# Three parts of the target scores summed by TensorE in PSUM and copied by ScalarE

## The edit

TensorE multiplies the one-hot matrix with each of the three parts in turn and lets PSUM accumulate them, so that 64 columns hold the finished scores instead of 192 with the parts. ScalarE copies them into SBUF, after the exponentials of batch j+1. The parts are stored one after the other instead of interleaved. The value of batch j+2 is formed after VectorE's sixth addition instead of after its fifth, in the eight-head loop alone.

```diff
@@ -939,6 +939,13 @@
                                 act.wait_ge(dst_scores, n)
                             nc.scalar.activation(hotT[:, :, :], apartT[:, :, :], ACT.Relu, bias=ones[:, 0:1], scale=-1.0).then_inc(hotT_ready, 1)
 
+                        def keep_dst(n):
+
+                            act.wait_ge(dst_scores, n + 1)
+                            if later(n):
+                                act.wait_ge(sums_ready, n)
+                            nc.scalar.copy(at_dst[:, :], banks[:, 7, 0:GH]).then_inc(logit_ready, 1)
+
                         def own_logit(n):
 
                             act.wait_ge(logit_ready, n + 1)
@@ -979,9 +986,11 @@
                         if many:
                             one_hotT(0, 0)
                             one_hotT(1, 1)
+                            keep_dst(0)
                             own_logit(0)
                         exponent(0, 0)
                         if many:
+                            keep_dst(1)
                             one_hotT(2, 0)
                         rescaling(0)
 
@@ -999,6 +1008,8 @@
                                 node.act_own(act, last, load_ranked(ACT_ENGINE, last))
                             if inside(j + 1):
                                 exponent(j + 1, (r + 1) % RING)
+                            if many and inside(j + 2):
+                                keep_dst(j + 2)
                             if many and inside(j + 3):
                                 one_hotT(j + 3, (r + 3) % 2)
                             if even and last is not None:
@@ -1035,8 +1046,10 @@
                                 pe.wait_ge(hotT_ready, n + 1)
                                 pe.sem_inc(carriers, 1)
                             for q in range(first, end):
-                                last = nc.tensor.matmul(banks[:, 7, q * PART_W:(q + 1) * PART_W], hotT[:, q, :],
-                                                        score_parts[:, bass.ds(blocks[q], 1), :].squeeze(1), start=True, stop=True)
+                                for c in range(3):
+                                    last = nc.tensor.matmul(banks[:, 7, q * HEADS:(q + 1) * HEADS], hotT[:, q, :],
+                                                            score_parts[:, bass.ds(blocks[q], 1), c * HEADS:(c + 1) * HEADS].squeeze(1),
+                                                            start=(c == 0), stop=(c == 2))
                             if end == G:
                                 last.then_inc(dst_scores, 1)
 
@@ -1150,7 +1163,7 @@
 
                         def split_scores():
 
-                            part = [score_parts[:, :, c:PART_W:3] for c in range(3)]
+                            part = [score_parts[:, :, c * HEADS:(c + 1) * HEADS] for c in range(3)]
                             v.tensor_copy(part[0], scores[:, :, :]).then_inc(split_steps, 1)
                             dve.wait_ge(split_steps, 1)
                             v.tensor_tensor(scores[:, :, :], scores[:, :, :], part[0], ALU.subtract).then_inc(split_steps, 1)
@@ -1160,10 +1173,6 @@
                             v.tensor_tensor(scores[:, :, :], scores[:, :, :], part[1], ALU.subtract).then_inc(split_steps, 1)
                             dve.wait_ge(split_steps, 4)
                             v.tensor_copy(part[2], scores[:, :, :]).then_inc(parts_ready, 1)
-
-                        def keep_dst(n):
-                            dve.wait_ge(dst_scores, n + 1)
-                            v.tensor_reduce(at_dst[:, :], banks[:, 7, 0:G * PART_W].rearrange("p (g c) -> p g c", c=3), AX_X, ALU.add).then_inc(logit_ready, 1)
 
                         def value(n, u):
 
@@ -1286,7 +1295,6 @@
                             dve.wait_ge(cutoff_picked, 1)
                             v.tensor_copy(cutoff[:, :].rearrange("p (h k) -> p h k", h=2), banks[:, 2:4, 0:HALF]).then_inc(cutoff_kept, 1)
                             v.memset(rows[:, RING - 2:RING, :, ACC_W - 1:ACC_W], 1.0)
-                            keep_dst(0)
                         value(0, 0)
                         tile_maxima(0, 0)
                         all_maxima(0, 0)
@@ -1296,8 +1304,6 @@
                         if many:
                             leak(0, 0)
                         powers(0, 0)
-                        if many:
-                            keep_dst(1)
                         value(1, 1)
                         if many:
                             weigh(0, 0, 0)
@@ -1341,18 +1347,18 @@
                             add(3)
                             if more:
                                 powers(j + 1, un)
-                            if many and still:
-                                keep_dst(j + 2)
                             if k is not None and not even:
                                 node.dve_guess(dve, k)
                             add(4)
-                            if still:
+                            if not many and still:
                                 value(j + 2, (r + 2) % RING)
                             if last is not None and not even:
                                 node.dve_row(dve, last, b_last)
                             add(5)
                             if k is not None and not even:
                                 node.dve_refine(dve, k, 0)
+                            if many and still:
+                                value(j + 2, (r + 2) % RING)
                             if many and more:
                                 weigh(j + 1, un, 0)
                             add(6)
```

## The computation

```python
s = jnp.einsum('nhc,nhc->nh', Qh, Kh) / jnp.sqrt(jnp.float32(HEAD_DIM))
alpha = jax.nn.leaky_relu(s[src] + s[dst], NEG_SLOPE)
m = jax.ops.segment_max(alpha, dst, num_segments=N)
e = jnp.exp(alpha - m[dst])
denom = jax.ops.segment_sum(e, dst, num_segments=N)
a = e / denom[dst]
msg = Vh[src] * a[:, :, None]
attn = jax.ops.segment_sum(msg, dst, num_segments=N).reshape(N, D_MODEL)
```

## Baseline

| | before |
|---|---|
| time, median of 3 | 5639.42 us (5638.65 to 5645.7) |
| the profiled execution's own time | 5647.3 us |
| its span | 5645.5 us |
| TensorE busy (matmul) | 3936.9 us, 70% |
| VectorE busy | 3353.4 us, 59% |
| ScalarE busy | 2027.0 us, 36% |
| GpSimd busy | 3210.8 us, 57% |
| of 200 us within the eight-head loop (900 to 1100 us): TensorE, VectorE, ScalarE, GpSimd | 148.69, 152.92, 116.18, 129.99 us |
| TensorE's granted clock in that stretch | 0.70 of full speed |

### One profiled run, no edit

One profiled execution on the slowest core, in us unless ns is written; L12 is line 12 of the kernel. 1 busy time (PEld: TensorE's weight loads), 2 busy tenths in 40 slices (PEclk: granted clock), 3 DMA queues, 4 the chain that ended last, 5 costly groups with the idle time before them and its releaser, 6 DMA issues. The chain is left out here.

```text
span 5645.5 us, 67940 instructions
## 1 busy us (share of the span) xinstructions
PE 3936.9 (70%) x13730; PEld 2608.2 (46%) x13730; DVE 3353.4 (59%) x9609; ACT 2027.0 (36%) x5849; POOL 3210.8 (57%) x3433
## 2 busy tenths in 40 slices
PE   8667777777898477666676477776777466666566
PEld 5345545444655355555555355544555233333333
DVE  7577777777825466656666366666666344444434
ACT  2455555555544122222222355555556100000000
POOL 1466666666100666666665466666666466666665
PEclk9776676777899666767767666677666666666666
DMA  3344444444200444444443233333333233333332
GB/s 107 91 118 118 117 116 118 118 118 114 75 6 23 109 109 105 104 101 106 104 104 87 73 93 95 97 95 96 95 96 96 65 95 98 98 97 98 98 98 81
DMA packets 346051, 540.75 MB, mean 96 GB/s; under 512 B 75816, under 2 KB 237899, under 8 KB 345675
## 3 DMA queue, kind: packets, MB, share of 16 engines
q0 software_dynamic: 146432, 386.15, 25.4%
q1 hardware_dynamic: 191755, 142.86, 9.4%
q10 hardware_dynamic: 7488, 7.72, 0.4%
HBM read 506.37 MB, written 30.07 MB: 95 GB/s over the span
## 5 line engine op out<-in xcount | busy, mean ns | idle before, releaser
L747 POOL DMA_INDIRECT e_rows<-table,src_idx x2496 | 2364.1, 947 | 1663.9 <-issue 586.9
L811 DVE TENSOR_TENSOR acc<-acc,banks 128x273 f32 (+3 forms) x3328 | 1298.3, 390 | 1339.6 <-PE banks L799 555.6
L799 PE MATMUL banks<-e_rows,e_hot 128*128 128x128 f32 (+1 forms) x3328 | 1152.4, 473 | 716.8 <-issue 432.4
L799 PEld LDWEIGHTS banks<-e_rows,e_hot 128*128 128x128 f32 x3328 | 713.5, 261 | 1155.2 <-issue 699.8
L747 POOL DMA_INDIRECT edge_rows<-table,src_idx x832 | 796.5, 957 | 451.5 <-PE banks L799 199.9
L799 PE MATMUL banks<-edge_rows,e_hot 128*128 128x273 f32 x1664 | 766.4, 585 | 18.2 <-DVE edge_rows L1257 8.5
L799 PE MATMUL banks<-e_rows,e_weighted_hot 128*128 128x257 f32 x1664 | 697.1, 559 | 18.8 <-issue 9.8
L926 ACT ACTIVATE e_apart<-const,dst_loc 128x128 bf16<-128x128 f32 x1664 | 505.7, 388 | 15.9 <-PEq L527 9.0
L799 PEld LDWEIGHTS banks<-e_rows,e_weighted_hot 128*128 128x128 f32 x1664 | 404.3, 270 | 105.8 <-issue 31.9
L799 PEld LDWEIGHTS banks<-edge_rows,e_hot 128*128 128x128 f32 x1664 | 378.3, 266 | 89.4 <-issue 25.0
L1051 PE MATMUL banks<-reach,const 64*128 64x16 f32 x416 | 100.0, 316 | 291.6 <-issue 161.3
(11 more groups left out here) (314 smaller groups left out, 5206.5 us busy)
## 6 DMA issues: line engine op xcount, KB each, us to landing
e_edge_in<-in_edge_attr SPq DMA_DIRECT2D x832, 80.0 KB
e_rows<-table,src_idx POOLq DMA_INDIRECT x2496
e_node_rows<-node_line SPq DMA_DIRECT2D x104, 256.0 KB
edge_rows<-table,src_idx POOLq DMA_INDIRECT x832
table<-n_row SPq DMA_DIRECT2D x49, 132.0 KB, 1.7
table<-fn_row ACTq DMA_DIRECT2D x49, 129.0 KB
X<-in_x SPq DMA_DIRECT2D x1, 6272.0 KB
values<-table SPq DMA_DIRECT2D x49, 128.0 KB, 2.0
```

Of the source, the lines that this page charges most:

```text
L747: nc.gpsimd.indirect_dma_start(out=rows[:, u, q, 0:width], out_offset=None, in_=table, in_offset=bass.IndirectOffsetOnAxis(ap=at, axis=0)) ...
L799: nc.tensor.matmul(banks[:, 2 + q % turn, 0:width], onehot, rows, start=True, stop=True).then_inc(summed_tile, 1)
L811: nc.vector.tensor_tensor(at, at, banks[:, 2 + q % turn, 0:width], ALU.add).then_inc(added, 1)
```

## A guess before measuring

VectorE, nearly gapless but idling once a batch for ScalarE's exponential, and both engines' order set the period. Minus 0.26, plus about 0.2 (ScalarE), plus about 0.2 (TensorE): about 0.15 us a batch, 16 us over 104; 5655 us, range 5605 to 5705.

## On the chip

Change in run time: +0.61%.

| | before | after |
|---|---|---|
| time, median of 8 runs | 5638.13 us (5635.62 to 5645.7) | 5674.18 us (5665.61 to 5682.11) |
| ratio | | 1.0061, interval 1.005 to 1.0072 |
| profiled execution: span | 5645.5 us | 5672.8 us |
| its start to the first rescaling of the eight-head loop | 246.31 us | 253.60 us |
| first to last rescaling of that loop (103 periods) | 1222.6 us | 1244.7 us |

The change made the kernel 36 us slower. In the profiled pair 22.1 us of 27.3 arose inside the loop, 0.21 us a batch (22.1 / 103); 7.3 us arose ahead of it, and the rest of the kernel moved by 2.1 us only. (The other 9 us of the 36 are spread between executions: the profiled one of the kernel before took 5647.3 us, 9 us above that kernel's median.)

What follows compares the result with a forecast made beforehand.

Steps and rivals of the forecast that it cites:

- TensorE's products: Eight-head edge loop: sixteen more small products, at most 0.12 us each; about 0.2 us a batch of delay not absorbed by idle time.
- the 0.2: TensorE's term in the forecast sum: about 0.2 us a batch of its delay that idle time does not absorb.
- the sixth addition waiting for its sums: Sixth tile, behind ten added products: sums end some 0.6 us later than before, so VectorE waits again.
- ScalarE's chain: ScalarE's new copy between exponential and one-hot lengthens the path to the scale, about 0.2 us a batch.
- VectorE's saving: Reduction gone from between VectorE's additions: 0.26 us a batch, at most 27 us in all.
- The value one addition later: Value moved behind VectorE's sixth addition: it and TensorE's transpose behind it come later; no separate size given.

## Afterwards

### Why the prediction was right in direction and too small in size

The forecast was 5655 us in a range of 5605 to 5705, slower by 0.3%; measured were 5674.18 us, slower by 0.61% (interval 0.5 to 0.72%), 36 us instead of 16.

**Main cause.** The slowdown comes from the sixteen additional small products that TensorE makes in each of the 104 batches. With these alone, the reduction on VectorE replaced by a copy and nothing moved, the kernel took 1.0063 times the kernel before (the whole change: 1.0061); the changed kernel without them took 1.0 times. Together with the eight there were, they lengthened TensorE's stretches for the target scores from 0.99 to 1.68 us a batch. The cost does not grow in proportion: with each product made twice, 24 more a batch, the whole kernel took 1.0073 times the kernel before. And with two wide products that nobody reads instead, half as much additional time for TensorE, it took 1.0005 times the kernel before. Whether the small products cost by their number, their time or the granted clock stays open.

**TensorE's products: right cause, nearly the right sum, from parts that were off.** The forecast had at most 0.12 us for a product, half of that likelier, so about 1 us a batch, of which 0.2 us would not be absorbed by idle time; this share was not worked out. One product took 0.026 us at the lower clock level, 0.043 us on the mean with the longer groups (0.69 / 16), and the sums ahead of the sixth addition began 0.26 us later (0.87 - 0.61) and not 0.6. The loop with these products alone, and a copy for VectorE's reduction, was 25.5 us longer (1248.1 - 1222.6), 0.25 us a batch, so that the 0.2 came close in part by luck. The forecast also named the place, the sixth addition waiting for its sums: it waited 0.86 us in the batch shown, and waits for sums rose from 37.1 to 131.8 us. But the place is not the cause: with all products moved ahead of the maxima's transpose those waits fell to 2.1 us, a wait of 170.4 us arose at the maxima, and the kernel was slower still, 1.0084.

**ScalarE's chain: not seen.** The forecast added 0.2 us a batch because the new copy stands between the exponentials and the one-hot that leads to the scale. The copy takes 0.19 us, but VectorE's wait for the scale did not grow, it fell from 110.7 to 17.5 us, and to 47.7 us with the copy and the later value but no additional products, where the time was 1.0 times the kernel before. The copy is waited for elsewhere: with the value put back ahead of the sixth addition, VectorE waited 88.4 us for it.

**VectorE's saving: not there.** The forecast took 0.26 us a batch off. VectorE's busy time did fall (900.84 to 876.90 us in 1180), but without the additional products the kernel still gained nothing. VectorE had been idle for 279 of 1180 us (110.7 of them ahead of the rescaling, in 59 of some 99 batches, where the forecast read a wait in every one), so that its busy time was not the limit, as the forecast itself said; it subtracted 0.26 us all the same. The run without the additional products holds both this term and ScalarE's, minus 0.26 and plus 0.2, and shows that their sum is near nothing, as it is in the forecast; that each is nothing by itself is argued from the waits. That the two nearly cancel is why the forecast came out on the right side.

**What was missing.** In the sum stood +0.15 us a batch, 16 us; the profiled loop grew by 0.21, 22 us. A part of the rest is outside the loop: the profiled execution reached its first rescaling 7.3 us later (253.60 against 246.31 us). This part is not explained: the changed kernel with the value put back, whose opening is written alike, reached it at 246.12 us, and the one without the additional products at 226.55. Nor was it foreseen that where fifteen small products follow each other, the later ones can start 0.124 us apart instead of 0.026: 22 of 97 such groups did, together 14 us longer than 22 median ones. How much of the loss this makes was not tried. Not foreseen either was that TensorE's granted clock in the loop would fall, from 0.71 to 0.59, with which the unchanged tile sums were busy 91.5 us longer. How much of the loss goes through the clock stays open: two wide products, 448 columns, added to the change raised it to 0.64 and the ratio was 1.0058; 896 columns raised it to 0.66, the ratio 1.0082.

**The value one addition later: no cause.** The changed kernel with the value put back to its old place took 1.0052 times the kernel before (1.0035 to 1.0069), not to be told from the change.

### What to carry to other kernels

Before a sum of parts is moved from a reduction into PSUM accumulation, count the products it adds: here one product of 24 columns costs about as much as one of 8 (five took 0.61 us either way at the lower clock level), so three for one triples their number for nothing, and VectorE, 76% busy in the loop, gave up 0.26 us a batch for 0.69 us on TensorE, which was 73% busy there. Where two engines hand work to each other several times a batch, an idle gap ahead of one handover is not simply room to fill: 24 small products put into it appeared as a wait at the next, while two wide products ahead of the small ones, 0.32 us a batch, passed unnoticed. And where an engine waits once a round for others, shortening it may bring nothing; ask first for whom it would then wait.

### What the runs showed of the hardware

- Small bf16 products with a weight load each followed each other at 0.025 to 0.026 us both at the lower and at the higher clock level (six more in 0.15 us, ten more in 0.26 us). All 11 groups of fifteen that began at the higher level, and 11 of 86 at the lower, changed to 0.124 us from some product on, at an unchanged granted clock; with 24 in a row 43 of 95 groups did, all 43 that began at the higher level (there the clock fell during many of them). A group of five products of 24 columns with a wide one of 320 took 0.88 us at the lower and 0.47 us at the higher level.
- TensorE's granted clock in the loop moved with the kind of its work: 0.71 before, 0.59 with sixteen more small products, 0.58 with forty more, 0.66 with eight products of 8 columns instead of 24 (and ScalarE's copy), 0.73 with two wide products added to the kernel before (one profiled execution each). More busy time did not go with a higher clock.
- 448 columns a batch in two additional products cost nothing (1.0005, interval 0.9995 to 1.0015) in a loop in which TensorE was 73% busy (866.08 of 1180 us).
- ScalarE's exponential of the scale waited 297.7 us in 74 batches of the loop before for a release that the trace does not name, often some 4 us behind the recorded end of TensorE's products for it. What holds these releases back was not tried.
